# A first edge layer with roots once for three groups, stages over ten rounds, and own rows copied by VectorE

## The edit

The moments of three groups are kept in a new double buffer, and one set of root operations with 36 columns follows every third round instead of one with 12 in each. The lags of the stages go up to 10, where they went up to 5, and their order in the lists is new. TensorE's turning of source rows and of own rows become two stages with the u products between them. The copy of turned own rows from PSUM goes from ScalarE to VectorE. The buffer y has three slots where it had two.

```diff
+Y_LAG = 7
...
-        var = sb("var", [P, 6 * G])
+        var = sb("var", [P, 9 * G])
...
+        mv_e = sb("mv_e", [P, 2, 3, GT * G, 3])
+        rstd_e = sb("rstd_e", [P, 2, 3, GT * G])
+        nmr_e = sb("nmr_e", [P, 2, 3, GT * G])
...
-        y = sb("y", [P, 2, G, D])
+        y = sb("y", [P, 3, G, D])
...
-                    stages = [(gather_idx(ph, plane), 0), (xs_load, 1), (edge_load, 3), (goes_load, 5), (edge_store, done)]
+                    stages = [(gather_idx(ph, plane), 0), (xs_load, 1), (edge_load, 4), (goes_load, 6), (edge_store, done)]
...
-            edge_phase(e0, t1, 1, 11)
+            edge_phase(e0, t1, 1, 15)
...
+                def edge_norms(g):
+                    b, col = half(g), g.c % GT * G
+                    need(act, ph["root"], ROOT * (g.use(GT) + 1))
+                    need(act, ph["tr_s"], g.j - 2)
+                    scaled_by(hs[:, g.at(3), :, 0:D], xs[:, g.at(6), :, :], b, 0, col).then_inc(ph["norm_s"].sem, 1)
+                    need(act, ph["y"], g.j - 5)
+                    need(act, ph["tr"], g.j - 5)
+                    scaled_by(hd[:, g.at(6), :, :], xd[:, g.at(6), :, :], b, 1, col).then_inc(ph["norm"].sem, 1)
...
-                def evac_d(g):
-                    need(act, ph["tr"], g.j + 1)
-                    need(act, ph["z"], g.j - 5)
-                    nc.scalar.activation(hdT[0:D, g.at(6), :], bank[1][0:D, :], ACT.Copy).then_inc(ph["evac"].sem, 1)
...
                 def edge_y(g):
-                    standard(ph, g, y[:, g.at(2), :, :], 4, 2)
+                    at_roots = g.shift(Y_LAG)
+                    need(act, ph["root"], ROOT * (at_roots.use(GT) + 1))
+                    need(act, ph["yx"], g.j - 1)
+                    scaled_by(yg[:, g.at(2), :, :], y[:, g.at(3), :, :], half(at_roots), 2, at_roots.c % GT * G)\
+                        .then_inc(ph["norm_y"].sem, 1)
 
                 if first:
-                    pipelined(act, EG, [(evac_d, 1), (update_act, 3), (hidden, 1), (edge_y, 4), (half_gate, 1),
-                                        (norms, 0), (evac_s, 0)])
+                    pipelined(act, EG, [(update_act, 5), (edge_y, Y_LAG + 2), (half_gate, 4), (edge_norms, 2),
+                                        (evac_s, 2), (hidden, 3)])
...
                 if first:
-                    pipelined(pe, EG, [(hid, 1), (upd_u, 3), (messages, 1), (upd_z, 2), (tr, 0)])
+                    pipelined(pe, EG, [(upd_z, 5), (messages, 4), (hid, 3), (tr_source, 2), (upd_u, 6), (tr_own, 3)])
...
+                def own_copy(g):
+                    need(dve, ph["tr"], g.j + 1)
+                    need(dve, ph["z"], g.j - 5)
+                    dve.sem_inc(dve_turn, 1)
+                    nc.vector.tensor_copy(hdT[0:D, g.at(6), :], bank[1][0:D, :]).then_inc(ph["evac"].sem, 1)
+
+                def batch_roots(g):
+
+                    if g.c % GT == GT - 1:
+                        b = half(g)
+                        state = upto(g, EG, (ph["norm"], g.j - 5), (ph["norm_y"], g.j - 5 - Y_LAG), (ph["mx"], g.j + 1),
+                                     (ph["my"], g.j + 1 - Y_LAG))
+                        roots(mv_e[:, b, :, :, :].rearrange("p q c f -> p (q c) f"),
+                              scratch(3 * GT * G) + (rstd_e[:, b, :, :].rearrange("p q c -> p (q c)"),
+                                                     nmr_e[:, b, :, :].rearrange("p q c -> p (q c)")),
+                              state, ph["root"], ROOT * g.use(GT))
...
-                    stages = [(new_y, 4), (edge_moments, 0), (moments_y, 4), (times_g(ph), 5), (times_gate, 2), (new_x, 5),
-                              (sums, 2), (with_b, 0), (of_round, 0, EG + 4)]
+                    stages = [(new_y, Y_LAG), (edge_moments, 0), (moments_y, Y_LAG),
+                              (batch_roots, 0, (EG + Y_LAG + GT - 1) // GT * GT), (times_g(ph), Y_LAG + 3),
+                              (new_x, Y_LAG + 3), (with_b, 4), (times_gate, 4), (own_copy, 3), (sums, 4)]
```

More of the change, by code:

```diff
@@ L243, in build @@
         mv = sb("mv", [P, 3, 3, G, 3])
-        var = sb("var", [P, 6 * G])
[L245 to L248, removed]
+        var = sb("var", [P, 9 * G])
+        guess = sb("guess", [P, 9 * G])
+        sq = sb("sq", [P, 2, 9 * G])
+        res = sb("res", [P, 2, 9 * G])
+        root1 = sb("root1", [P, 9 * G])
         rstd = sb("rstd", [P, 3, 3, G])
@@ L915, in node_norm @@
                 ins.then_inc(nd["norm"].sem, 1)
[L917 to L925, removed]
             def norm_y(g):
@@ L971, in _, with scaled_by @@
                     nc.scalar.activation(carry[:], bank[7][0:D, 0:EG], ACT.Copy).then_inc(carried, 1)
+                def scaled_by(into, x, b, q, col):
+                    for c in range(G):
+                        ins = nc.scalar.activation(into[:, c, :], x[:, c, :], ACT.Identity if q == 2 else ACT.Relu,
+                                                   bias=nmr_e[:, b, q, col + c:col + c + 1],
+                                                   scale=rstd_e[:, b, q, col + c:col + c + 1])
+                    return ins
+                def edge_norms(g):
[6 more added lines that the diff above has]
+                    scaled_by(hd[:, g.at(6), :, :], xd[:, g.at(6), :, :], b, 1, col).then_inc(ph["norm"].sem, 1)
                 def norms(g):
-                    need(act, ph["root"], (ROOT if first else ROOT + 1) * (g.j + 1))
+                    need(act, ph["root"], (ROOT + 1) * (g.j + 1))
                     need(act, ph["tr_s"], g.j - 2)
                     normed(hs[:, g.at(3), :, 0:D], xs[:, g.at(6), :, :], g.at(3), 0).then_inc(ph["norm_s"].sem, 1)
-                    if first:
-                        need(act, ph["y"], g.j - 5)
                     need(act, ph["tr"], g.j - 5)
-                    normed(hd[:, g.at(6), :, :], (xd if first else xn)[:, g.at(6), :, :], g.at(3), 1)\
+                    normed(hd[:, g.at(6), :, :], xn[:, g.at(6), :, :], g.at(3), 1)\
                         .then_inc(ph["norm"].sem, 1)
@@ L1170, in _, with tr_source @@
                     pe.wait_ge(carried, 1)
-                def tr(g):
+                def tr_source(g):
                     need(pe, ph["norm_s"], g.j + 1)
@@ L1179, in tr, with tr_own @@
                     ins.then_inc(ph["tr_s"].sem, 1)
+                def tr_own(g):
                     need(pe, ph["norm"], g.j + 1)
@@ L1247, in upd_u, with tr @@
                     ins.then_inc(ph["u"].sem, 1)
+                def tr(g):
+                    tr_source(g)
+                    tr_own(g)
                 if first:
-                    pipelined(pe, EG, [(hid, 1), (upd_u, 3), (messages, 1), (upd_z, 2), (tr, 0)])
+                    pipelined(pe, EG, [(upd_z, 5), (messages, 4), (hid, 3), (tr_source, 2), (upd_u, 6), (tr_own, 3)])
                 else:
@@ L1303, in _ @@
             nc.vector.memset(mv_d[:], 1.0)
+            nc.vector.memset(mv_e[:], 1.0)
             nc.vector.memset(aggT[:, 2, :], 0.0).then_inc(const_step, 1)
@@ L1498, in times @@
                     dve.sem_inc(dve_turn, 1)
+                    if ph is e0:
+                        need(dve, ph["xr"], g.j)
                     nc.vector.tensor_tensor(yx[:], yg[:, g.at(2), :, :], wide(rows[:, 0, :]), ALU.mult)\
@@ L1607, in edge_moments @@
                     dve.sem_inc(dve_turn, 1)
-                    pair_stats(xs[:, g.at(6), :, :], mv[:, g.at(3), 0, :, :])
-                    pair_stats((xd if first else xn)[:, g.at(6), :, :], mv[:, g.at(3), 1, :, :]).then_inc(ph["mx"].sem, 1)
+                    if first:
+                        b, col = half(g), g.c % GT * G
+                        pair_stats(xs[:, g.at(6), :, :], mv_e[:, b, 0, col:col + G, :])
+                        pair_stats(xd[:, g.at(6), :, :], mv_e[:, b, 1, col:col + G, :]).then_inc(ph["mx"].sem, 1)
+                        return
+                    pair_stats(xs[:, g.at(6), :, :], mv[:, g.at(3), 0, :, :])
+                    pair_stats(xn[:, g.at(6), :, :], mv[:, g.at(3), 1, :, :]).then_inc(ph["mx"].sem, 1)
+                def own_copy(g):
[12 more added lines that the diff above has]
+                              state, ph["root"], ROOT * g.use(GT))
                 def spread(g):
@@ L1638, in new_y @@
                     need(dve, ph["u"], g.j + 1)
-                    need(dve, ph["norm_y"], g.j - 1)
+                    need(dve, ph["norm_y"], g.j - 2)
                     dve.sem_inc(dve_turn, 1)
-                    nc.vector.tensor_tensor(y[:, g.at(2), :, :], hd[:, g.at(6), :, :], tok(bank[7]), ALU.add)\
+                    nc.vector.tensor_tensor(y[:, g.at(3), :, :], hd[:, g.at(6), :, :], tok(bank[7]), ALU.add)\
                         .then_inc(ph["y"].sem, 1)
@@ L1646, in moments_y @@
                     dve.sem_inc(dve_turn, 1)
-                    pair_stats(y[:, g.at(2), :, :], mv[:, g.shift(4).at(3), 2, :, :]).then_inc(ph["my"].sem, 1)
+                    at_roots = g.shift(Y_LAG)
+                    col = at_roots.c % GT * G
```

(11 more changed lines are left out.)

## The computation

```python
def _L0_gnn_ref(x, edge_index, edge_attr, ...):
    src, dst = (edge_index[0], edge_index[1])
    edge_input = jnp.concatenate([x[src], edge_attr], axis=-1)
    messages = _gelu(edge_input @ mW1 + mb1) @ mW2 + mb2
    gates = jax.nn.sigmoid(_gelu(edge_input @ gW1 + gb1) @ gW2 + gb2)
    aggregated = jax.ops.segment_sum(messages * gates, dst, num_segments=x.shape[0])
    combined = jnp.concatenate([x, aggregated], axis=-1)
    update = _gelu(combined @ uW1 + ub1) @ uW2 + ub2
    h = x + update
    mu = jnp.mean(h, axis=-1, keepdims=True)
    var = jnp.mean(jnp.square(h - mu), axis=-1, keepdims=True)
    return (h - mu) * jax.lax.rsqrt(var + 1e-05) * ln_g + ln_b
...
h = jnp.maximum(_layernorm(x, axis=-1), 0.0)
x = x + _L0_gnn_ref(h, edge_index, edge_attr_32, ...)
```

## The kernel as it stood

| what | before |
| --- | --- |
| time, median of 3 runs (lowest to highest) | 5837.07 us (5836.72 to 5844.94) |
| profiled execution: its own time, its span | 5826.76 us, 5825.0 us |
| busy over the span: PE, DVE, ACT, POOL | 75%, 70%, 58%, 59% |
| mean granted TensorE clock | 0.852; 1.00 in the stretches from 1500 to 2100 us |
| first edge layer, from the stretches in which its tanh runs | about 1400 to 2260 us |
| 1600 to 2000 us: ScalarE's scaling of y, own and source rows | 76.8, 76.5 and 76.5 us |
| one round: start of the y add to the end of its third pair of statistics | 1808.64 to 1810.78 us |
| one round: eleven root operations, first start to last end | 1813.87 to 1816.09 us |

### Its profile

One profiled execution on the slowest core, in us unless ns is written; L12 is line 12 of the kernel. 1 busy time (PEld: TensorE's weight loads), 2 busy tenths in 40 slices (PEclk: granted clock), 3 DMA queues, 4 the chain that ended last, 5 costly groups with the idle time before them and its releaser, 6 DMA issues. The chain is left out here.

```text
span 5825.0 us, 111968 instructions
## 1 busy us (share of the span) xinstructions
PE 4363.6 (75%) x21371; PEld 2820.2 (48%) x21371; DVE 4058.4 (70%) x12862; ACT 3380.6 (58%) x8530; POOL 3416.7 (59%) x3543
## 2 busy tenths in 40 slices
PE   4776999997999997999997888788888883222222
PEld 1223666664444444555554666566656652222221
DVE  6886777777888887888886888788866663222222
ACT  4665888887999995666664555455545551111110
POOL 5762555554544434444444666566657767777777
PEclk9998999998999998999998888788878985555555
DMA  2322455554333334555555777566656762222222
GB/s 65 79 64 62 139 153 147 149 150 119 96 94 93 94 88 104 147 144 147 143 148 135 190 196 195 149 162 163 164 152 183 185 172 61 64 66 62 69 69 54
DMA packets 1179006, 716.06 MB, mean 123 GB/s; under 512 B 907477, under 2 KB 1130977, under 8 KB 1178888
## 3 DMA queue, kind: packets, MB, share of 16 engines
q1 hardware_dynamic: 1065928, 565.81, 35.2%
q0 software_dynamic: 112960, 148.99, 11.5%
HBM read 484.13 MB, written 232.61 MB: 123 GB/s over the span
## 5 line engine op out<-in xcount | busy, mean ns | idle before, releaser
L762 POOL DMA_INDIRECT xs<-t,idx x1176 | 1121.5, 954 | 906.9 <-DMA idx<-at 518.0
L1264 PE MATMUL bank<-ident,msg 128*96 128x128 f32 (+1 forms) x1568 | 304.0, 328 | 858.9 <-ACT msg L1062 768.8
L762 POOL DMA_INDIRECT xs<-c,idx x784 | 759.6, 969 | 294.2 <-issue 232.8
L1062 ACT ACTIVATE msg<-xs,now 128x96 f32<-128x96 f32 x784 | 229.1, 363 | 1063.8 <-DMA xs<-c,idx 713.7
L1264 PEld LDWEIGHTS bank<-ident,msg 128*96 128x96 f32 (+1 forms) x1568 | 216.4, 161 | 1019.0 <-ACT msg L1062 646.6
L1275 PE MATMUL bank<-w,aggT 96*128 96x96 f32 (+1 forms) x3136 | 549.3, 333 | 110.9 <-DVE aggT L1581 110.8
L762 POOL DMA_INDIRECT xd<-in_x_dram,idx x392 | 376.5, 960 | 411.2 <-DVE xn L1651 229.5
L1756 DVE SCALAR_TENSOR_TENSOR y<-bank,now,rows 128x96 f32<-128x96 f32 x392 | 97.2, 310 | 714.1 <-PE bank L1275 714.1
L1275 PEld LDWEIGHTS bank<-w,aggT 96*128 96x128 f32 (+1 forms) x3136 | 514.0, 248 | 139.5 <-issue 93.3
L762 POOL DMA_INDIRECT got<-info_d,idx x392 | 385.0, 982 | 329.9 <-DMA found<-got 216.5
L1581 DVE TENSOR_TENSOR_SCAN aggT<-goes,aggT,bank 96x512 f32<-96x512 f16 (+1 forms) x392 | 495.8, 1265 | 18.8 <-PE bank L1264 18.8
(11 more groups left out here) (245 smaller groups left out, 11048.3 us busy)
## 6 DMA issues: line engine op xcount, KB each, us to landing
t<-xn SPq DMA_DIRECT2D x294, 192.0 KB
xd<-t SPq DMA_DIRECT2D x294, 192.0 KB, 3.5
goes<-goes_d SPq DMA_DIRECT2D x392, 128.0 KB
xd<-in_x_dram SPq DMA_DIRECT2D x196, 192.0 KB, 3.3
t<-xo SPq DMA_DIRECT2D x196, 192.0 KB
hd<-t SPq DMA_DIRECT2D x196, 192.0 KB
hs<-t SPq DMA_DIRECT2D x196, 192.0 KB
c<-xn SPq DMA_DIRECT2D x196, 192.0 KB
```

What stands on the lines that cost most here:

```text
L762: nc.gpsimd.indirect_dma_start(out=into, out_offset=None, in_=table, in_offset=bass.IndirectOffsetOnAxis(ap=indices, axis=0)).then_inc(don ...
L1264: ins = nc.tensor.transpose(bank[g.at(2)][0:m, c * P:(c + 1) * P], msg[:, g.at(2), c, 0:m], ident[:])
```

## Measured

The edit cost 6.6% of the run time.

The changed kernel takes 6225.95 us (median of 4 runs, 6219.12 to 6231.84) where the kernel before, on the same chip, takes 5841.0 us (5836.72 to 5846.43). The ratio is 1.066, with a 95% interval of 1.0644 to 1.0676: 385 us more. The profiled execution spans 6221.3 us at a mean granted TensorE clock of 0.829.

The account below looks back on a forecast made before the run. The prediction took a one-round loop across VectorE, TensorE and ScalarE to bound the first edge layer. Loop +196 us, wait for wide roots +66 and filling and draining about 15 gave +277 us: 6115 us, range 6020 to 6210.

Parts of the forecast that it names:

- the side: Whole kernel: slower by over 0.2%, chance 0.93; within 0.2%, chance 0.02.
- a loop of one round: First edge layer, from scan through TensorE and ScalarE to next scan: 10.0 us a round, 2.0 over before, +196 us.
- busy time would not set the new round: First edge layer: by busy time alone about 7.1 us a round, but the new order closes a longer loop.
- The wait for the wide roots: First edge layer, every third round: ScalarE's scaling of y waits 2.0 us for VectorE's roots, 33 rounds, +66 us.
- the clock of TensorE: First edge layer: no term for a lower clock; durations taken from the kernel before were added unchanged.
- filling and draining: First edge layer: five more rounds, partly empty, add about 15 us.
- the other side: Engines drift apart, hiding the loop; ScalarE and TensorE set 7.2 us a round, about 5770 us; faster by over 0.2%: 0.05.

Follow-up runs that it names:

- the best variant: Changed kernel with the scan ahead of the own-rows copy and ScalarE using the roots of three groups earlier: 5883.87 us, ratio 1.0079.

## Review

### Why the prediction had the side and the cause right and the size too small

**The main cause is a loop of one round that the new order of stages closes.** One round stands for one group of 512 edges in each stage. VectorE's scan ends a round; TensorE's update products, first in the next round, wait for it; ScalarE's update activation waits for them, then scales y, takes the tanh and scales the source rows; TensorE turns the source rows, does the u products and only then turns the own rows; VectorE copies those out of PSUM and only then scans again. With the scan put ahead of the copy, and nothing else changed, the kernel went from 6225.95 to 6010.66 us. With TensorE's turn of own rows moved ahead of the source rows instead, it took 5953.6 us. The prediction named this loop and put it at 10.0 us a round. Alone and at full clock a round measured 10.21 us. In that kernel ScalarE scales by the roots of three groups earlier, which leaves out the right normalisation but keeps the work, and nine idle matmuls fill TensorE's gap. That step holds.

**ScalarE was the bound before, and relieving it brought nothing.** Its busy time in 400 us fell from 384 to 236 us, mostly because 34 rounds fit in and not 50. The copy, 0.59 us on ScalarE, takes 0.69 us on VectorE. The forecast said that busy time would not set the new round, and it didn't.

**The wait for the wide roots was sized right for the full clock, and its price was too small.** In every third round ScalarE waits for the root operations on 36 columns. The prediction gave 2.0 us for this, 66 us in all. With TensorE's gap filled the trace shows waits of 1.9 us (23.2 us, 12 times in 35 rounds). In the changed kernel itself they are shorter, 12.3 us in 34 rounds, by an estimate 35 us over the layer; in one of its rounds ScalarE, held up by slow update products, came to the scaling of y only 0.17 us before the roots were there. But taking the wait out, with the rest of the changed kernel kept, gave 6225.95 - 6114.57 = 111 us, and with the idle matmuls in both kernels 6167.49 - 6059.45 = 108 us. Behind this wait TensorE stands for up to 3.1 us, and with the gap filled what follows runs at the lower clock: four turned blocks took 0.98 us in place of 0.60.

**The step that failed is the clock of TensorE, which the prediction put at nothing.** It took all durations from a kernel in which the granted clock was 1.00 in this layer, and added them up as if they would stay. In the changed kernel it was 0.82: TensorE waits 2.2 us a round for copy and scan, and in one round of its trace, from 1804.23 us on, the two update products then started 1.79 us apart and not 0.86. These products lie in the loop. In 400 us of the changed kernel they were busy 3.1 us a round, in the kernel with the loop alone and idle matmuls (42.8 + 39.8 us in 39 rounds) 2.1 us: so, by an estimate, 1.0 us a round or about 100 us over the layer goes to the lower clock in the loop, whichever wait lowered it. With the roots' wait already out, nine idle matmuls in that gap brought the clock from 0.91 to 1.00 and the kernel from 6114.57 to 6059.45 us, 55 us. So the loop costs twice: the wait that it makes lowers the clock, and the lower clock lengthens it. The Trainium skill, TensorE: Matmul & The Clock Gate, section "HAM oscillation — how this bites in real kernels", describes a kernel whose passes each start slow because each ends with a wait. The traces agree in part: in that round the products after a wait of 2.12 us ran at the lower clock, but with the roots' wait taken out both products after a wait of 2.18 us took the usual 1.10 and 1.02 us in a round; in the mean the changed kernel was granted 0.82 against 1.00.

**The sum, in rounds.** A round was 8.01 us before and is 11.84 us. The loop at full clock makes 10.21 (+2.20), the clock that its gap loses 10.89 (+0.68), the wait for roots with its own loss of clock 11.84 (+0.95). Times 97 that is 213 + 66 + 92 = 371 us (the 66 us for the clock are 55 by whole kernels, as above). From the layer's first gather to its first gated message it takes 31.0 us where it took 19.7 us, 11 us more, as more stages have to fill, and 1 us more to drain. Together 383 us of the 385 that the layer lost. The prediction had 196 for the loop, nothing for the clock, 66 for the roots and 15 for filling and draining, 277 us, so 6115 us, and its upper bound of 6210 us left too little room for the clock. The split goes by the order in which the waits were taken out; the part of the clock that the roots' wait brings on stands in the 92 us.

**Rivals.** That the copy and the wide roots cost VectorE too much, or that ten rounds take too long to fill and drain, is refuted as the main cause: with both of them kept, but neither the scan behind the copy nor a wait for fresh roots, the kernel took 5883.87 us, 0.8%, 45 us, above its own run of the kernel before. Of these the wide roots have a part: they delay the scan, and TensorE stood for it 19.9 us in 48 rounds, an estimate of 41 us over the layer. That the lost clock alone did it is refuted too: with the loop in and the clock at 1.00 it took 6059.45 us. Open is how the 111 us of the wait for roots divide between standing and clock: the waits would make 35 us of standing by the changed kernel's trace, and 1.91 x 33 = 63 us by that with TensorE's gap filled.

**Cutting the loop alone did not bring the other side.** The prediction's way to a faster kernel was that the loop would be hidden. But under it lies a second loop of one round without VectorE: update products, update activation, y, tanh, source rows, turn, u products, turn of own rows, next update products, 7.80 us in the trace of the kernel without the two waits. The prediction did not see it and put the round that ScalarE and TensorE could reach at 7.2 us; the best variant measured 8.37 us a round, still above the 8.01 before.

### What to carry to other kernels

Lags say how far apart stages may run, but the order of stages within each engine's round decides whether a chain that crosses engines comes back within one round. Before moving work off the busiest engine, walk every cross-engine chain through the lists: add up the durations until it returns to where it started and divide by the number of rounds it spans; if that is longer than the busiest engine's work, the move can't help. If TensorE stands waiting in such a loop, allow for its part at the lower clock as well: here it took 3.1 us a round in place of 2.1.

### What the runs showed that had not been expected

- In the kernel that scales by the roots of three groups earlier and keeps the loop, no wait of TensorE was longer than 2.2 us, rounds took 10.9 us and TensorE was busy 304 of 400 us; still the granted clock was 0.91, and filling the gap brought it to 1.00. In the changed kernel, where waits of up to 3.1 us behind the roots come on top, it was 0.82. The length of the wait alone doesn't tell: in the first of these two kernels, products of one round after a wait of 2.18 us took the usual 1.10 and 1.02 us.
- Idle matmuls made the kernel faster: nine in each round, some 2 us of extra work on the engine, took 58 us off the changed kernel.
- The idle matmuls can also cost time. Where another wait had lowered the clock just before them, they took 3.47 us in place of 2.17, and TensorE came to its update products about 1 us after the scan's end.
